# Attention layers of 16 heads: four K projections placed ahead of the norm's turns, weight splits across the layer boundary, and the bias row added within the last chunk

## The edit

The four K projections of a layer's first chunk (early) are issued on PE at the start of the norm stage, ahead of its transposes. Two of them go into the usual two banks, two into the banks of the probabilities' turns; the norm's transposes move to the banks of the scores. Their evictions stay in the layer. The first layer's closing barrier is of PE, ACT and DVE alone, so that SyncE and POOL go on to the second layer's weights, whose splits wait for the first layer's last chunk where they reuse a tile. The split of the first layer's V weights waits for the norm's rows, and that of the first chunk's output weights waits until the norm is over. The bias row is spread and evicted in the middle of the last chunk (`r`), and DVE adds it there (`ra`), in place of four additions after the end.

```diff
-            banks = {("k", 0, 0): A, ("k", 0, 1): BB, ("q", 0): A, ("v", 0): BB, ("k", 1, 0): A, ("v", 1): BB,
+            TA, TB = 2, 3
+            early = {("k", 0, 0): A, ("k", 0, 1): BB, ("k", 1, 0): TA, ("k", 1, 1): TB}
+            banks = {("r", 0): A, ("k", 0, 0): A, ("k", 0, 1): BB, ("q", 0): A, ("v", 0): BB, ("k", 1, 0): A, ("v", 1): BB,
...
-                t.1.0 t.1.1 th.1.0 th.1.1 pv.0.6 pv.0.7 a.0 pv.1.0 t.1.2 t.1.3 th.1.2 th.1.3 pv.1.1 o.0.0
-                t.1.4 t.1.5 th.1.4 th.1.5 pv.1.2 o.0.1 pv.1.3 t.1.6 t.1.7 th.1.6 th.1.7 o.0.2 pv.1.4 pv.1.5
+                t.1.0 t.1.1 th.1.0 th.1.1 pv.0.6 pv.0.7 a.0 r.0 pv.1.0 t.1.2 t.1.3 th.1.2 th.1.3 ra.0 ra.1 pv.1.1 o.0.0
+                t.1.4 t.1.5 th.1.4 th.1.5 ra.2 ra.3 pv.1.2 o.0.1 pv.1.3 t.1.6 t.1.7 th.1.6 th.1.7 o.0.2 pv.1.4 pv.1.5
...
+            in_steps = [s_ for s_ in steps if s_[0] or s_[1:] not in early]
...
-            done = new_barrier()
+            done = new_barrier(ENGINES if nth else 3)
...
             def pool_(pool, b):
-                pool.memset(row[:, :], 0.0).then_inc(row_clear, 1)
-                pool.wait_ge(row_loaded, r * 16 + 16)
...
-                        if c:
-                            if name == "o":
+                        if name == "o":
+                            if c:
                                 wait_full(pool, r, c, ("o", 1, 3))
                             else:
-                                wait_full(pool, r, c - 1, {"k": ("k", 1, 1), "q": ("q", 1), "v": ("v", 3)}[name])
+                                pool.wait_ge(xk_done, r + 1)
+                                pool.memset(row[:, :], 0.0)
+                                pool.drain().then_inc(row_clear, 1)
+                                pool.wait_ge(row_loaded, r * 16 + 16)
+                        elif c or nth:
+                            wait_full(pool, *((r, c - 1) if c else (r - 1, C - 1)),
+                                      {"k": ("k", 1, 1), "q": ("q", 1), "v": ("v", 3)}[name])
+                        elif name == "v":
+                            pool.wait_ge(sem("xn_done"), b * norms[0] * LT + LT)
...
+            def pe_early(pe, b):
+                for x in early:
+                    pe_k(pe, b * 2 + nth, 0, x)
...
             def pe_(pe, b):
-                pe.wait_ge(xk_done, r + 1)
-                for c, *x in steps:
+                for c, *x in in_steps:
...
-                pe.wait_ge(row_done, r + 1)
-                pe.matmul(ps[:, T_BANK, :], ones[:, :], row_p.h[:, :], start=True, stop=False)
-                pe.matmul(ps[:, T_BANK, :], ones[:, :], row_p.l[:, :], start=False, stop=True)
...
+                    elif x[0] == "r":
+                        wait_full(act, r, c, x)
+                        act.activation(row[:, :], bank(c, x), ACT.Copy).then_inc(row_out, 1)
...
+                    elif x[0] == "ra":
+                        lt = x[1]
+                        dve.wait_ge(row_out, r + 1)
+                        wait_freed(dve, r, c, ("o", 1, lt))
+                        dve.tensor_tensor(X[:, lt, :], X[:, lt, :], row[:, :], ALU.add).then_inc(row_added, 1)
...
-                dve.drain()
-                for lt in range(LT):
-                    dve.tensor_tensor(X[:, lt, :], ps[:, T_BANK, :], X[:, lt, :], ALU.add)
...
+            ahead_in["n" + i_] = pe_early
...
             def pe_(pe, b):
+                if tag in ahead_in:
+                    ahead_in[tag](pe, b)
                 for lt in range(LT):
                     pe.wait_ge(xn_done, run(b) * LT + lt + 1)
                     for c in range(KC):
-                        i = pe.transpose(ps[:, T_BANK + c, lt * P:(lt + 1) * P], xn[:, lt, c * P:(c + 1) * P], ident[:, :])
+                        i = pe.transpose(ps[:, S_BANK + c, lt * P:(lt + 1) * P], xn[:, lt, c * P:(c + 1) * P], ident[:, :])
```

More of the change, by code:

```diff
@@ L977, in wide @@
                 pv.0.0 pv.0.1 t.0.4 t.0.5 th.0.4 th.0.5 pv.0.2 pv.0.3 t.0.6 t.0.7 th.0.6 th.0.7 pv.0.4 pv.0.5
-                t.1.0 t.1.1 th.1.0 th.1.1 pv.0.6 pv.0.7 a.0 pv.1.0 t.1.2 t.1.3 th.1.2 th.1.3 pv.1.1 o.0.0
-                t.1.4 t.1.5 th.1.4 th.1.5 pv.1.2 o.0.1 pv.1.3 t.1.6 t.1.7 th.1.6 th.1.7 o.0.2 pv.1.4 pv.1.5
+                t.1.0 t.1.1 th.1.0 th.1.1 pv.0.6 pv.0.7 a.0 r.0 pv.1.0 t.1.2 t.1.3 th.1.2 th.1.3 ra.0 ra.1 pv.1.1 o.0.0
+                t.1.4 t.1.5 th.1.4 th.1.5 ra.2 ra.3 pv.1.2 o.0.1 pv.1.3 t.1.6 t.1.7 th.1.6 th.1.7 o.0.2 pv.1.4 pv.1.5
                 o.0.3 rz.1 pv.1.6 pv.1.7 a.1""")
[L981 to L985, removed]
+            steps = [(c,) + x for c in range(C) for x in order if (c or x[:2] != ("o", 1)) and (c == C - 1 or x[0] not in ("r", "ra"))]
+            in_steps = [s_ for s_ in steps if s_[0] or s_[1:] not in early]
+            work, turns, hi_of, xo_of = {}, {}, {}, {}
+            last_in, ahead_of, ends = [None] * 4, {}, {}
+            for s_ in [(0,) + x for x in early] + in_steps:
                 c, x = s_[0], s_[1:]
@@ L988, in wide @@
                 if key in banks and (c, key) not in work:
-                    bk = banks[key]
-                    work[c, key] = (bk, per_bank[bk])
-                    per_bank[bk] += 1
+                    bk = work[c, key] = banks[key] if c else {**banks, **early}[key]
                     ahead_of[c, key], last_in[bk] = last_in[bk], (c, key)
+                if key in banks and (x[0] != "pv" or x[2] == ST - 1):
+                    ends[c, key] = len(ends)
                 if x[0] in "xo":
@@ L996, in wide @@
                     turns[c, x[1], x[2]] = len(turns)
-                if x[0] in "kqa":
-                    hi_of[c, x] = len(hi_of)
+            for s_ in steps:
+                if s_[1] in "kqa":
+                    hi_of[s_[0], s_[1:]] = len(hi_of)
+            n_ends = len(ends)
             n_turns, n_hi, n_xo = len(turns), len(hi_of), len(xo_of)
             n_s = C * 2 * LT
-            full = [sem(f"{tag}_bank_full{i}") for i in range(2)]
+            full, row_added = sem(tag + "_bank_full"), sem(tag + "_row_added")
+            row_out = sem(tag + "_row_out")
             xo_done = sem(tag + "_xo_done")
@@ L1024, in bank @@
             def bank(c, key):
-                return ps[:, R_BANK + work[c, key][0], :]
+                return ps[:, (R_BANK, R_BANK + 1, T_BANK, T_BANK + 1)[work[c, key]], :]
             def wait_freed(eng, r, c, key):
-                if key[0] in "xo":
+                if key[0] == "r":
+                    eng.wait_ge(row_out, r + 1)
+                elif key[0] in "xo":
                     eng.wait_ge(xo_done, r * n_xo + xo_of[c, key] + 1)
@@ L1039, in wait_full @@
             def wait_full(eng, r, c, key):
-                bk, n = work[c, key]
-                eng.wait_ge(full[bk], r * per_bank[bk] + n + 1)
+                eng.wait_ge(full, r * n_ends + ends[c, key] + 1)
             def view(name):
@@ L1052, in sp_ @@
                 r = b * 2 + nth
-                sp.wait_ge(row_clear, r + 1)
-                sp.dma_start(row[0:1, :], t["L2_xattn_bo" + i_].unsqueeze(0)).then_inc(row_loaded, 16)
                 for c in range(C):
@@ L1065, in sp_ @@
                                              ).then_inc(rows_loaded, 16)
-                barrier(sp, done, b)
+                    if c == 0:
+                        sp.wait_ge(row_clear, r + 1)
+                        sp.dma_start(row[0:1, :], t["L2_xattn_bo" + i_].unsqueeze(0)).then_inc(row_loaded, 16)
+                if nth:
+                    barrier(sp, done, b)
             def pool_(pool, b):
                 r = b * 2 + nth
-                pool.memset(row[:, :], 0.0).then_inc(row_clear, 1)
-                pool.wait_ge(row_loaded, r * 16 + 16)
                 for c in range(C):
@@ L1098, in pool_, with pe_k @@
                 pool.tensor_tensor(row_p.l[:, :], row[:, :], as_f32(row_p.h[:, :]), ALU.subtract).then_inc(row_done, 1)
-                barrier(pool, done, b)
+                if nth:
+                    barrier(pool, done, b)
+            def pe_k(pe, r, c, x):
+                _, u, h = x
+                wait_bank(pe, r, c, x)
+                if u == 0 and h == 0:
+                    pe.wait_ge(split, split_no(r * C + c, "k"))
+                for k in range(KC):
+                    i = mm3(pe, bank(c, x), w["k"][:, k, u * P:(u + 1) * P], CT[:, k, h * 512:(h + 1) * 512],
+                            k == 0, k == KC - 1)
+                i.then_inc(full, 1)
+            def pe_early(pe, b):
+                for x in early:
+                    pe_k(pe, b * 2 + nth, 0, x)
             def pe_(pe, b):
                 r = b * 2 + nth
-                pe.wait_ge(xk_done, r + 1)
-                for c, *x in steps:
+                for c, *x in in_steps:
                     x = tuple(x)
                     g = r * C + c
-                    if x[0] in ("k", "q", "v", "x", "o"):
+                    if x[0] in ("q", "v", "x", "o", "r"):
                         wait_bank(pe, r, c, x)
```

(26 more changed lines are left out.)

## What the kernel has to compute

```python
def _cross_attention(q_in, kv_in, wq, bq, wk, bk, wv, bv, wo, bo, bias_k, bias_v):
    qh = (q_in @ wq + bq).reshape(b, q_len, H, K)      # H = 16, K = 128
    kh = (kv_in @ wk + bk).reshape(b, t, H, K)
    vh = (kv_in @ wv + bv).reshape(b, t, H, K)
    kh, vh = ...                                        # one more key and value: bias_k, bias_v
    weights = softmax(qh @ kh / sqrt(K))
    return (weights @ vh) @ wo + bo
def _forward(x, xf_1, xf_2, ...):
    x = x + _cross_attention(_layer_norm(x, ln1), xf_1, ...1)
    x = x + _cross_attention(_layer_norm(x, ln2), xf_2, ...2)
    return x + mlp(_layer_norm(x, ln_mlp))
```

## The kernel as it stood

| | before |
|---|---|
| median of 3 runs | 4391.94 us (4382.46 to 4394.99) |
| profiled execution | 4386.62 us, its span 4384.8 us |
| granted clock of TensorE, mean | 0.963 |
| PE busy | 3985.0 us (91%) |
| DVE busy | 2591.4 us (59%) |
| ACT busy | 1861.2 us (42%) |
| POOL busy | 1221.3 us (28%) |

### Profiler output for the unedited kernel

How to read it: one execution, slowest core, us unless ns; L and a number is a source line. 1 busy time by engine, 2 the same in 40 slices (tenths; PEclk the granted TensorE clock), 3 DMA queues, 4 the chain that set the end, 5 groups by cost and what they waited for, 6 DMA issues and landing times. The chain is left out here.

```text
span 4384.8 us, 55237 instructions
## 1 busy us (share of the span) xinstructions
PE 3985.0 (91%) x21018; PEld 2964.1 (68%) x21018; DVE 2591.4 (59%) x4130; ACT 1861.2 (42%) x3286; POOL 1221.3 (28%) x1326
## 2 busy tenths in 40 slices
PE   6899699997999989998878996999979999899988
PEld 5655488886888877543665554888868888775436
DVE  2588655566555665455535885565666556654555
ACT  2487344343434431455124883443434344314541
POOL 1543222132213313221215422131322223131213
PEclk9999799998999999999998997999989999999999
DMA  1211111111101102221222111010111011132212
GB/s 69 61 35 24 39 37 34 32 39 34 37 22 44 39 29 87 54 58 29 80 77 67 36 18 47 29 44 22 39 34 37 22 44 39 39 90 48 51 29 89
DMA packets 167573, 195.62 MB, mean 45 GB/s; under 512 B 18627, under 2 KB 123272, under 8 KB 167310
## 3 DMA queue, kind: packets, MB, share of 16 engines
q1 hardware_dynamic: 142734, 151.15, 11.2%
q0 software_dynamic: 24576, 40.94, 4.8%
HBM read 149.02 MB, written 2.10 MB: 34 GB/s over the span
## 5 line engine op out<-in xcount | busy, mean ns | idle before, releaser
L1293 DVE TENSOR_TENSOR w_pt_lo<-ps,w_pt_hi 128x512 fp32r<-128x512 f32 x512 | 334.8, 685 | 154.1 <-ACT w_pt_hi L1227 154.1
L1082 POOL CAST w_wo_hi<-w_raw 128x1024 fp32r<-128x1024 f32 x32 | 34.1, 1065 | 1323.2 <-PE ps L148 1323.2
L1227 ACT ACTIVATE w_pt_hi<-ps 128x512 fp32r<-128x512 f32 x512 | 281.3, 595 | 200.5 <-PE ps L1161 200.5
L897 DVE CUSTOM_DVE_ANT_0 g_units<-ps,g_mask 128x1024 f32<-128x1024 f32 x256 | 311.1, 1217 | 81.4 <-PE ps L760 81.3
L1700 ACT ACTIVATE h_pt<-ps,zero_col 128x512 f32<-128x512 f32 x384 | 257.1, 686 | 231.8 <-PE ps L1656 230.3
L1749 DVE TENSOR_REDUCE h_mxs<-ps 128x1 f32<-128x512 f32 x384 | 243.6, 684 | 161.6 <-PE ps L1645 159.9
L1276 DVE TENSOR_REDUCE w_mx<-ps 128x1 f32<-128x1024 f32 x256 | 311.9, 1218 | 31.5 <-PE ps L148 31.5
L1161 PE MATMUL ps<-ident,w_p 128*128 128x128 f32 x2048 | 279.1, 275 | 39.4 <-DVE w_pt_lo L1293 39.4
L772 PE MATMUL ps<-ident,g_units 128*128 128x128 f32 x2048 | 291.2, 283 | 20.2 <-ACT g_turned L851 18.0
L843 ACT ACTIVATE g_units<-g_units,g_nmx 128x1024 f32<-128x1024 f32 x256 | 294.6, 1151 | 17.9 <-DVE g_nmx L897 15.1
L1161 PEld LDWEIGHTS ps<-ident,w_p 128*128 128x128 f32 x2048 | 235.4, 140 | 95.9 <-DVE w_pt_lo L1293 66.5
(11 more groups left out here) (357 smaller groups left out, 10265.3 us busy)
## 6 DMA issues: line engine op xcount, KB each, us to landing
w_raw<-in_L_xattn_wk SPq DMA_DIRECT2D x32, 512.0 KB, 3.4
w_raw<-in_L_xattn_wq SPq DMA_DIRECT2D x32, 512.0 KB, 3.5
w_raw<-in_L_xattn_wv SPq DMA_DIRECT2D x32, 512.0 KB, 3.6
w_raw<-in_L_xattn_wo SPq DMA_DIRECT2D x32, 512.0 KB, 3.6
mlp_raw<-in_L_xattn_w_fc SPq DMA_DIRECT2D x64, 256.0 KB, 3.1
mlp_raw<-in_L_xattn_mlp_w SPq DMA_DIRECT2D x64, 256.0 KB, 3.2
h_ks<-h_k_hi POOLq DMA_DIRECT2D x64, 192.0 KB, 3.0
g_qs<-g_q_hi POOLq DMA_DIRECT2D x256, 32.0 KB, 1.9
```

What stands on the lines that cost most here:

```text
L897: dve.tensor_tensor_reduce(units[:, q % U, :].rearrange("p (h w) -> p h w", h=2), ps[:, 2 * (q % 2):2 * (q % 2) + 2, :], mask[:, q % 4, :] ...
L1227: act.activation(pt.h[:, x[2] % 4, :], ps[:, T_BANK + tn % 2, :], ACT.Copy).then_inc(t_hi, 1)
L1293: dve.tensor_tensor(pt.l[:, x[2] % 4, :], ps[:, T_BANK + tn % 2, :], as_f32(pt.h[:, x[2] % 4, :]), ALU.subtract).then_inc(t_free, 1)
```

## Forecast, written ahead of the run

PE bounds the chunks, so only its idle stretches at the norms can give time. Per pass 14 + 17 + 2.5 less 2 x 5.3, about 23 us; two passes give 46 us: 4346 us, range 4328 to 4366 us.

## Timing with the edit

Run time stayed within half a per cent, down by 0.48%.

| | before | changed |
|---|---|---|
| median | 4389.13 us (5 runs) | 4367.5 us (5 runs, 4365.53 to 4369.97) |
| ratio to before | | 0.9952, 95% interval 0.9939 to 0.9965 |
| profiled span | 4384.8 us | 4368.2 us |
| granted clock, mean | 0.963 | 0.966 |

The change gains 21.6 us, 0.48%. The forecast was a gain of 46 us (4346 us from 4392). First the head of the changed kernel's page: PE does the same 21018 matmuls, and DVE is 31 us less busy.

What follows compares the result with a forecast made beforehand.

Steps and rivals of the forecast that it cites:

- PE's idle time at the norms could hold K: At the norms: early K fits PE's idle stretches, so Q starts 14 us sooner in the first layer; 17 us in the second.
- POOL slowed DVE in the norms: Second layer's norm: with POOL's splits out of the way, rows, XT's low parts and small operations shrink some 9 us together.
- V's later split: First layer's norm: with V's weights split later, DVE's operations should shrink; part of the 14 us expected there.
- what the first chunk gives back: Costs set against the gain: V's second quarter waits some 2.2 us for its bank, and PE restarts cold, 1.6 us.
- one cold start of PE: Cost set against the gain: PE restarts cold, 1.6 us.
- the row in the last chunk: Last chunk: the row's additions, moved there, cost DVE 1 to 2 us.
- its 2.5 us at the end: After the second layer: the additions there go, a gain of 2.5 us per pass.
- The exposed part of K in the second norm: Second layer: the norm gives only some 6.5 us of cover, so about 4.4 us of K stay exposed.
- The rival of the forecast, DVE late for the turns inside the chunks: Inside chunks: moved evictions, additions and splits hold PE up some 15 us a layer, ending near 4405 us; slower given 0.02.

## Afterwards

### Why the prediction was wrong

The main cause of the measured 21.6 us: the change takes POOL's weight splits out of the norms, which is worth about 30 us by itself (with no early K projection and the row added at the end as before, the kernel was 30.4 us faster than before); the four early K projections then cost 9 us instead of bringing their own gain (added to that kernel, they left a gain of 21.1 us; moving the row as well gives the measured 21.6). With two of them early instead of four the gain was 43.3 us.

- **That PE's idle time at the norms could hold K: right.** In the first pass the first layer's Q starts 31.5 us after the norm's first moments; before, the same point (Q's start put back by the 5.5 us of the two K projections then still to come) lay at 46.2 us. That is a lead of 14.7 us, forecast 14. In the second layer Q starts at 1077.5 us instead of 1096.1 on the same count, with the last chunk ending at the same time in both profiles: a lead of 18.6 us, forecast 17. In the second pass the leads are 13.7 and 18.5 us.
- **That POOL slowed DVE in the norms: right, and larger than anything else.** Alone, with the splits moved, the norms fell from 68.8 to 49.2 us in sum over four layers and the small casts behind the second norm from 4 to 0.5 us. The first layer's share comes from the first output weights' split and the row's sums, not from V's later split, as I had put it: with V's delay removed the norm stayed at 12.32 us; with the output split and the sums beside the norm it took 15.5 and 15.8 us.
- **The step that failed: what the first chunk gives back**, put at 2.2 us for V's bank and 1.6 us for one cold start of PE, 3.8 us a layer. By the first chunk's first row sums the lead had shrunk from 14.7 to 6.9 us and from 18.6 to 8.8 us, so 7.8 and 9.8 us a layer were lost (9.9 and 7.6 in the second pass). Over four layers that is 20 us more than forecast. The K projections of the second head had stood in three gaps, and I priced one: with those two put back in the chunk, and 5.5 us more of matmuls in it, the stretch to the first row sums took 44.2 to 45.3 us, with all four out 44.8 to 46.8. Ahead of V's second quarter PE waits 2.1 us, as forecast; ahead of the third scores 1.7 us, where it had not waited; ahead of `x` 1.2 us, before 0.3. Behind the wait of 2.1 us the clock fell again, from 1.00 to half, which cost another 1.5 us (some 15 matmuls spaced 0.21 instead of 0.115 us), and in some layers once more. Nine useless matmuls in the one wait made the kernel 6.3 us faster than the change; useless matmuls in all three idle stretches 10.1 us; another bank for V's second quarter, which takes wait and fall away, 11.3 us.
- **A second step, mis-sized: the row in the last chunk**, put at 1 to 2 us a layer, cost 3.3 us: the last two row sums lie 21.0 us apart instead of 17.75. In the profile the row's matmuls wait 1.41 us for the first head's eviction, which leaves their bank, and two output products wait 0.5 us each for DVE, late by the additions. That is 7 us over four layers more than forecast. With the leads 3.5 us larger in sum than forecast, 46 plus 3.5 less 20 and 7 is 22.5, near the 21.6 measured. With the row back at the end the gain was 21.1 us, so its 2.5 us at the end bought nothing. With the row's matmuls in a bank that had long been free, and its additions spread, the stretch shrank to 19.0 and 17.8 us.
- **The exposed part of K in the second norm was seen (4.4 us) and not weighed.** The sum compared the whole change with before, so it hid that four projections were worse than two: with four the turns begin 11.1 us after PE's restart in the second norm, with two 5.6 us, and DVE, idle 7.26 us meanwhile, needs the turns. In the first layer's norms DVE idled 3.3 and 4.4 us there, where the forecast had K done when the rows are nearly ready; with no K early it was 2.2 and 1.9. The forecast never asked what each part brings without the others.
- **The rival of the forecast, DVE late for the turns inside the chunks, 15 us a layer, did not come about:** the seven chunks between first and last row sums grew by 0.7 us in sum over four layers, though the second layer's splits run in them.

The row of the changed kernel's timeline in which the row's matmuls wait, and the two row sums around it:

```profile
1031.17 1.20 DVE L1331 TENSOR_TENSOR w_zx<-w_z,w_ex 128x4 f32<-128x4 f32 x1
...
1039.65 0.50 PE L1142 MATMUL ps<-w_rowp_hi,ones 128*128 128x512 f32 x1 [1.41 <-DVE w_att_lo L1337]
...
1045.38 0.50 PE L146 MATMUL ps<-w_wo_hi,w_att_hi 128*128 128x512 f32 x1 [0.47 <-DVE X L1351]
...
1048.44 0.50 PE L146 MATMUL ps<-w_wo_hi,w_att_hi 128*128 128x512 f32 x1 [0.53 <-DVE X L1351]
...
1052.20 0.15 DVE L1331 TENSOR_TENSOR w_zx<-w_z,w_ex 128x4 f32<-128x4 f32 x1
```

All figures of single layers and stretches are of one profiled execution for each kernel, and the smaller differences of medians (6 us) are within what their intervals allow. What stays open: why the late fall of the clock in the first chunk comes in some layers and not in others behind the same waits. It is worth about 2 us a layer (stretches of 44.8 and 46.8 us within one profile) and blurs comparisons of that size.

### What to carry to other kernels

Work that is moved out of a full list of steps was also covering evictions there: go through the list step by step and ask, for each removed step, which bank or eviction the next one now meets first, and whether the idle time lets the clock fall. Moved work should fill a gap on the critical path without standing ahead of what that path needs next: here two projections ahead of the turns, one behind them, and one left in the chunk gave 74.8 us, together with a bank of its own for the first Q and a better place for the row, while all four ahead gave 21.6. And when a change bundles parts, price each alone: one of them (the splits moved out of DVE's way) was worth more than the whole.

### What the runs showed of the hardware that I had not expected

A wait of PE of 2.14 us was followed by a fall of the granted clock to half, though PE had been at 2.4 GHz before it and had resumed at that clock for 0.5 us; filling the wait with matmuls kept the clock at 1.00. With useless matmuls in three waits a layer the kernel was 10.1 us of 4367 faster.

DVE operations between SBUF tensors stretched while POOL split weights: four normalisations took 1.92 us alone, and 6.24, 4.67 and 7.03 us beside POOL (the last two in the kernel before, second and first layer), and a cast of 16 columns took 2.0 instead of 0.18 us. Other DVE operations kept their time beside the same splits: the two that read the turned rows from PSUM took 1.53 us while POOL split Q's weights, and 1.53 without; the four moments, with one SBUF input each, took 2.47 us in both. The Trainium skill, page "SBUF — State Buffer", section "Who interferes with whom", says that a DVE operation in a two-port mode and GpSimd shut each other out of a shared pair of ports for a whole instruction, that one with two SBUF inputs contends with GpSimd instructions that read SBUF, and that one with at most one SBUF input outside those modes does not contend. XT's low parts, with two SBUF inputs, took 7.12 us beside the splits and 2.6 without, which agrees; so do the normalisations, if they run in a two-port mode, which no run here shows. In the kernel before, first pass (the first layer's normalised rows, and the second layer's read of the turned rows with POOL's split beside it):

```profile
507.44 7.03 DVE L1896 TENSOR_SCALAR n_xn<-X,n_mv,n_rs 128x512 f32<-128x512 f32 x4
...
1070.28 1.53 DVE L1902 TENSOR_SCALAR n_tmp<-ps,cols 128x512 f32<-128x512 f32 x2 [1.00 <-PE ps L1835]
...
1070.32 2.35 POOL L1085 TENSOR_TENSOR w_wq_lo<-w_raw,w_wq_hi 128x1024 fp32r<-128x1024 f32 x1
...
1079.08 2.00 DVE L1236 CAST w_xk_hl<-cols 128x16 fp32r<-128x16 f32 x1 [0.23 <-DVEq L232]
```
